# Spreading the vector engine's side work of a graph network's preparation stage over more steps

## The chip, the cores and the metric

The kernel runs on one core of one Trainium2 chip. The metric is the device time of the whole kernel in microseconds; lower is better. Times inside the kernel are microseconds from the start of the profiled span.

## The reference

Two graph layers over N = 6250 nodes with 256 features and E = 206250 edges, sorted by destination:

```python
deg_isqrt = max(segment_sum(1, dst), 1) ** -0.5
h = relu(layernorm(x))
agg = segment_sum(edge_weight * h[src], dst)                    # first sweep over the edges
y = relu(batchnorm((agg + eps * h) @ w1.T)) @ w2.T * deg_isqrt
x = x + relu(batchnorm(y)) + h
h = relu(layernorm(x))
x = x + segment_sum(messages(h[src], edge_attr_4, edge_attr_10), dst) / 4   # second sweep
```

Since the product with w1 is linear, the kernel takes it ahead of the first sweep: it gathers rows of g = h @ w1.T.

## The kernel before

`build` calls six stages one after the other: `prepare`, `sweep_one`, `second_product`, `between`, `sweep_two`, `output`. Each is a block in which all engines run their own programs and meet at the end. The change is in `prepare` alone.

**The pipeline of `prepare`.** It walks over PAIRS = 25 pairs of node tiles (256 nodes each), one step per pair. In step i:

- the sync engine (SP) issues the load of x (L348, four buffers), then some tables in steps 0 and 3 to 6 (`tables`), then the store of xh of step i - 2 (L323) and of g of step i - 4 (L318). The load of step i stands behind the store of xh of step i - 3, which waits for GpSimd;
- the vector engine (DVE) takes the statistics (L265 to L270, `variance`), waits for ScalarE's root (L285), forms the factors (L276, L278, `norm_factors`), copies the transposed h of step i - 1 out of PSUM (L377, `hT_out`), and then does what `aside(i)` holds for this step;
- ScalarE takes the root, applies layernorm and relu (L518), copies g of step i - 2 out (L500) and the transposed g of step i - 3 (L506);
- TensorE transposes h (L543), multiplies step i - 1 by w1 (L554), transposes g of step i - 2 (L566);
- GpSimd adds x and h (L620).

**The side work, `aside(i)`.** While the pairs go by, the vector engine works out, for each group of 512 edges, which nodes they reach. The destinations lie in DST_TILES = 4 tiles of 128 x 512. For tile k there are three pieces: a cast to float (L395), a select and a chunk minimum (L398, L400), three small reductions (L402 to L404). Then come six blocks that stand once each: the diagonals of spans and minima (L407 to L415); the diagonals of the fourth tile and the split of source numbers (L419 to L431); reading the spans that TensorE has spread over all partitions (L436 to L450); window positions (L457 to L464 and `windows`); the dense part's bases (L467 to L479); the round counts and relative positions (L482 to L491). Nearly every operation is followed by a wait for its own end (`link`).

The pieces are tied to steps by `at(i, n)`, which holds only when i is a Python number. So all steps with side work have to be written out ahead of the loop: the vector engine's steps 0 to 15 are, 16 to 23 are a loop of two turns with four steps each, and 24 follows.

TensorE spreads the spans with two pairs of matmuls (L586, L587 behind its step 7, and L581, L582 behind its step 10) into banks 6 and 7. The first waits for the diagonals (`col_ready`), the second also for the vector engine's reading of the first (`spans_read`); the vector engine waits for both in turn (`spread`).

**The sweeps.** `sweep_one` and `sweep_two` loop over groups of 512 edges; GpSimd gathers their rows with indirect DMAs (L758 and L1159), 128 rows each, TensorE sums them. Their vector engine programs are loops of 23 and 25 turns.

Of the kernel before, what the change touches and what calls it, by code (L numbers as in the profile page):

```python
# [48 lines left out]
PAIRS = -(-N // (2 * P))  # L49
# [12 lines left out]
NEIGHBOURS = 16.0  # L62
DST_TILES = -(-RUNS // P) + -(-DENSE_SB // P)
DENSE_TILE = DST_TILES - 1
assert DENSE_TILE * P >= RUNS and DENSE_SB <= P and DST_TILES * P >= SB
TILE_ROWS = tuple(min(P, RUNS - P * k) for k in range(DENSE_TILE)) + (DENSE_SB,)

# [220 lines left out]
def prepare(nc, m, w, x, idx1_rows, dst_rows):  # L288
# [4 lines left out]
    with ctx:  # L293
# [71 lines left out]
        def _(dve):  # L365
# [24 lines left out]
            def aside(i):  # L390

                for k in range(DST_TILES):
                    if at(i, k + 1):
                        dve.wait_ge(dst_in[k], 16)
                        link(nc.vector.tensor_copy(m.dst_f[:, k, :], m.dst_f[:, k, :].bitcast(i32)))  # L395
                    chunks = [v[:, k, :].rearrange("p (j e) -> p j e", j=J) for v in (m.dst_f, m.dst_z)]
                    if at(i, k + 2):
                        link(nc.vector.scalar_tensor_tensor(m.dst_z[:, k, :], m.dst_f[:, k, :], float(FAR),  # L398
                                                            m.dst_f[:, k, :], ALU.is_lt, ALU.mult))
                        link(nc.vector.tensor_reduce(m.colmin8[:, k, :], chunks[0], AX.X, ALU.min))  # L400
                    if at(i, k + 3):
                        nc.vector.tensor_reduce(m.colmin[:, k:k + 1], m.colmin8[:, k, :], AX.X, ALU.min)  # L402
                        link(nc.vector.tensor_reduce(m.colspan8[:, k, :], chunks[1], AX.X, ALU.max))
                        link(nc.vector.tensor_reduce(m.colspan[:, k:k + 1], m.colspan8[:, k, :], AX.X, ALU.max))  # L404
                if at(i, DST_TILES + 3):
                    dve.wait_ge(constants, 3)
                    nc.vector.tensor_tensor(m.colspan8[:, :, :], m.colspan8[:, :, :], m.colmin8[:, :, :], ALU.subtract)  # L407
                    link(nc.vector.tensor_tensor(m.colspan[:, :], m.colspan[:, :], m.colmin[:, :], ALU.subtract))
                    for k in range(DST_TILES):
                        for diag, col in ((m.diag_span, m.colspan), (m.diag_min, m.colmin)):  # L410
                            last = nc.vector.tensor_scalar(diag[:, P * k:P * (k + 1)], m.ident[:, :], col[:, k:k + 1],
                                                           None, ALU.mult)
                    last.then_inc(col_ready, 1)
                    quarters = m.ident[:, :].rearrange("p (s q n) -> p s n q", s=2, n=W)
                    link(nc.vector.tensor_reduce(m.stacked[:, :].rearrange("p (s n) -> p s n", s=2), quarters, AX.X, ALU.add))  # L415
                if at(i, DST_TILES + 4):
                    dve.wait_ge(small_in, 16 * 2)

                    nc.vector.tensor_scalar_mul(m.fc2[:, :], m.fc2[:, :], SILU_NORM / HID ** 0.5 / NEIGHBOURS ** 0.5)  # L419
                    for diag, col in ((m.diag_span8, m.colspan8), (m.diag_min8, m.colmin8)):  # L420
                        last = nc.vector.tensor_tensor(
                            diag.rearrange("p (j n) -> p j n", j=J), m.ident[:, :].unsqueeze(1).to_broadcast([P, J, P]),
                            col[:, DENSE_TILE, :].unsqueeze(2).to_broadcast([P, J, P]), ALU.mult)
                    last.then_inc(col_ready, 1)
                    dve.wait_ge(src_in, 16)
                    nc.vector.tensor_scalar(m.low_i, m.src_i, P - 1, None, ALU.bitwise_and)
                    link(nc.vector.tensor_scalar(m.high_i, m.src_i, 7, None, ALU.logical_shift_right))
                    nc.vector.tensor_copy(m.lo[:, 0:ALL_CHUNKS], m.low_i)
                    nc.vector.tensor_copy(m.lo[:, ALL_CHUNKS:], m.low_i[:, 0:CHUNKS])
                    nc.vector.memset(m.code[:, ALL_CHUNKS:], 0.0)  # L430
                    link(nc.vector.tensor_copy(m.code[:, 0:ALL_CHUNKS], m.high_i))  # L431
                if at(i, DST_TILES + 5):
                    dve.wait_ge(spread, 1)
                    dve.wait_ge(constants, 5)

                    nc.vector.tensor_reduce(m.spanmax[:, :], spans[:, 0:DST_TILES * P], AX.X, ALU.max)  # L436
                    runs, dense = bases[:, 0:RUNS], bases[:, P * DENSE_TILE:P * DENSE_TILE + DENSE_SB]
                    by_turn = m.base_bc[:, 0:TURNS1 * TURN1].rearrange("p (i u) -> p i u", u=TURN1)
                    whole = TURNS1 * GATHERED
                    nc.vector.memset(m.base_bc[:, REAL_SB:], 0.0)  # L440
                    nc.vector.tensor_scalar_min(m.base_bc[:, TURNS1 * TURN1:REAL_SB], runs[:, whole:], float(NPAD - W))
                    nc.vector.tensor_scalar_min(by_turn[:, :, 0:GATHERED], runs[:, 0:whole].rearrange("p (i u) -> p i u", u=GATHERED),
                                                float(NPAD - W))
                    nc.vector.tensor_scalar_min(by_turn[:, :, GATHERED:], dense.rearrange("p (i u) -> p i u", u=DENSE),
                                                float(NPAD - W)).then_inc(spans_read, 1)
                    nc.vector.memset(m.window[:, :], 0.0)
                    places = m.deg_lo[:, 0:2 * W].rearrange("p (s n) -> p s n", s=2)
                    link(nc.vector.tensor_tensor(places, m.stacked[:, :].rearrange("p (s n) -> p s n", s=2),
                                                 m.iota0[:, :].unsqueeze(1).to_broadcast([P, 2, W]), ALU.mult))
                    link(nc.vector.tensor_reduce(m.in_quad[:, :], m.deg_lo[:, 0:2 * W], AX.X, ALU.add))  # L450
                if at(i, DST_TILES + 6):
                    by_turn = m.base_bc[:, 0:TURNS1 * TURN1].rearrange("p (i u) -> p i u", u=TURN1)
                    to_turn = m.window[:, 0:TURNS1 * GROUPS1].rearrange("p (i q) -> p i q", q=GROUPS1)
                    for a in range(SLOTS):
                        part = slice(W * a, W * (a + 1))
                        n = len(range(a, TURN1, SLOTS))
                        nc.vector.tensor_scalar(to_turn[part, :, 0:n], by_turn[part, :, a::SLOTS], m.in_quad[part, 0:1], None, ALU.add)  # L457
                        last = nc.vector.tensor_scalar(m.window[part, TURNS1 * GROUPS1:], m.base_bc[part, TURNS1 * TURN1 + a:REAL_SB:SLOTS],
                                                       m.in_quad[part, 0:1], None, ALU.add)
                    link(last)  # L460
                    nc.vector.tensor_scalar_add(m.window_end[:, :], m.in_quad[:, :], float(NPAD - W))
                    dve.wait_ge(rel_in, 16)
                    rel = m.rel[:, :, :].rearrange("p t j -> p (t j)")
                    link(nc.vector.tensor_copy(rel, rel.bitcast(i32)))  # L464
                    windows(nc, m, link)
                if at(i, DST_TILES + 7):
                    nc.vector.memset(m.base8_f[:, 0:CHUNKS], 0.0)  # L467
                    dve.wait_ge(spread, 2)
                    link(nc.vector.tensor_scalar(m.passed, m.thresh, m.spanmax[:, 0:1], None, ALU.is_le))
# [8 lines left out]
                    to = m.base8_f[:, CHUNKS:].rearrange("p (i v j) -> p i v j", v=DENSE, j=J)  # L478
                    last = nc.vector.tensor_scalar_min(to, chunk[0:1], float(NPAD - WD))  # L479
                    link(last)  # L480
                if at(i, DST_TILES + 8):
                    link(nc.vector.tensor_scalar(m.thresh, m.thresh, m.spanmax[:, 0:1], None, ALU.is_le))  # L482
                    link(nc.vector.tensor_reduce(m.rounds_f[:, 0:1], m.thresh, AX.X, ALU.add))
                    nc.vector.tensor_scalar_add(m.rounds_i[0:1, :], m.rounds_f[0:1, :], 1.0)
# [5 lines left out]
                    code = m.code[:, 0:ALL_CHUNKS]  # L490
                    link(nc.vector.scalar_tensor_tensor(code, code, float(WD), m.rel8[:, :], ALU.mult, ALU.add))  # L491

            node_pairs(dve, step, peeled=16, unroll=4)
            hT_out(PAIRS - 1, 0, False)

        @block.scalar
# [38 lines left out]
        def _(pe):  # L535
# [34 lines left out]
            def step(i, u, s, first):  # L570
# [3 lines left out]
                    multiply(i - 1, 1 - b, first or at(i, 2))  # L574
                if not first:
                    transpose_g(i - 2, b, at(i, 2, 3))
                if at(i, DST_TILES + 6):
                    pe.wait_ge(col_ready, 2)
                    pe.wait_ge(spans_read, 1)
                    pe.sem_inc(mark_pe, 1)  # L580
                    nc.tensor.matmul(spans[:, :], m.ones[:, :], m.diag_span8, start=True, stop=True)  # L581
                    nc.tensor.matmul(bases[:, :], m.ones[:, :], m.diag_min8, start=True, stop=True).then_inc(spread, 1)  # L582
                if at(i, DST_TILES + 3):

                    pe.wait_ge(col_ready, 1)
                    nc.tensor.matmul(spans[:, 0:DST_TILES * P], m.ones[:, :], m.diag_span, start=True, stop=True)  # L586
                    nc.tensor.matmul(bases[:, 0:DST_TILES * P], m.ones[:, :], m.diag_min, start=True, stop=True).then_inc(spread, 1)  # L587
# [1134 lines left out]
```

## Time and profile before

| | us |
|---|---|
| median of 3 runs | 3931.99 |
| lowest, highest | 3930.17, 3934.01 |
| the profiled execution | 3935.59 |
| its span | 3933.8 |
| vector engine busy | 1876.9 (48%) |
| GpSimd busy | 2807.4 (71%) |

The span is the time from the first to the last instruction of the profiled execution; its own time is 1.79 us longer. In a row of the page behind the "|" stand the busy time of the group, the mean length of one in ns, and after the next "|" the idle time of the engine just ahead of them, and what ended it. In a row of a timeline, "[0.94 <-DMA rows<-in_x]" means that the engine was idle for 0.94 us and a DMA that loads x ended it. DVE is the vector engine, ACT ScalarE, PE TensorE, POOL GpSimd, SPq the sync engine's queue.

### The profile page before, as it was taken

To read this page: it belongs to the slowest core of one execution; us is meant where nothing else is said; L and a number is where in the kernel's file an instruction comes from. 1 tells how busy PE (TensorE), PEld (TensorE's weight loads), DVE (VectorE), ACT (ScalarE), POOL (GpSimd) and SP (SyncE) were. 2 spreads that over 40 slices of the span, in tenths; PEclk is the share of its full clock that TensorE was granted. 3 is DMA by queue.
4 is the path that set the end of the run, shared out by engine and by line. 5 is a ranking of instruction groups with operands and counts; after the bars stand their busy time and mean duration, and the time that the engine had idled before them with its cause. 6 is when DMAs were issued, how large, how long until landed. Compare 5 with 4: busy or idle time off the path is not lost. (4 is left out here: it accounts for less than half of the span.)

```text
span 3933.8 us, 63262 instructions
## 1 busy us (share of the span) xinstructions
PE 3067.9 (78%) x14734; PEld 2072.3 (53%) x14734; DVE 1876.9 (48%) x5907; ACT 776.5 (20%) x2151; POOL 2807.4 (71%) x2819
## 2 busy tenths in 40 slices
PE   6788888888788887448777777777777777777778
PEld 5555656555565555225555555555555555554457
DVE  7444444444444444564444444444444444444443
ACT  4321221212212121251111111111111111111110
POOL 2677777777777777337777777777777777777771
PEclk9988989899998898657888888878887778788889
DMA  5433333333333333443333333333333333333335
GB/s 173 130 102 102 103 103 102 102 103 102 103 103 102 103 102 103 151 143 108 107 106 107 107 105 107 106 106 107 106 108 106 107 107 107 106 107 106 107 106 161
DMA packets 234571, 435.77 MB, mean 111 GB/s; under 512 B 89399, under 2 KB 140667, under 8 KB 234406
## 3 DMA queue, kind: packets, MB, share of 16 engines
q0 software_dynamic: 132672, 362.46, 31.3%
q1 hardware_dynamic: 95226, 66.48, 5.8%
q10 hardware_dynamic: 6636, 6.40, 0.5%
q8 instruction: 15, 0.25, 0.0%
q14 instruction: 22, 0.18, 0.0%
HBM read 402.49 MB, written 32.64 MB: 111 GB/s over the span
## 5 line engine op out<-in xcount | busy, mean ns | idle before, releaser
L1159 POOL DMA_INDIRECT rows<-h_tab,idx x1612 | 1609.4, 998 | 497.0 <-issue 438.1
L1190 PE MATMUL bank<-rows,work 128*128 128x256 f32 x3232 | 1081.9, 494 | 459.8 <-DMA rows<-h_tab,idx 457.2
L758 POOL DMA_INDIRECT rows<-g_tab,idx x1152 | 1129.3, 980 | 359.5 <-issue 349.1
L1190 PEld LDWEIGHTS bank<-rows,work 128*128 128x128 f32 x3232 | 763.2, 248 | 665.9 <-issue 535.4
L1255 DVE TENSOR_TENSOR scratch<-scratch,fc 128x256 f32<-128x256 f32 x406 | 173.7, 428 | 901.5 <-ACT scratch L1216 900.7
L779 PE MATMUL bank<-big,work 128*120 128x256 f32 x2254 | 533.8, 387 | 0.3
L779 PEld LDWEIGHTS bank<-big,work 128*120 128x120 f32 x2254 | 397.5, 183 | 67.0
L1226 ACT ACTIVATE work<-bank 128x64 f32<-128x64 f32 x404 | 90.5, 224 | 1612.9 <-PE bank L1190 1612.9
L769 PE MATMUL bank<-big 128*128 128x294 f32 x920 | 337.7, 494 | 59.2 <-DVE big L961 58.2
L1170 PE MATMUL bank<-scratch 40*128 40x256 f32 x812 | 321.9, 480 | 7.8 <-PEq L1462 7.3
L1247 DVE TENSOR_TENSOR work<-work,scratch 128x512 f32<-128x512 f32 x405 | 280.8, 693 | 72.7 <-DVE work L1241 72.7
L961 DVE TENSOR_SCALAR big<-iota_d,cols 128x294 f32<-128x294 f32 x460 | 203.1, 451 | 194.3 <-PE bank L769 174.4
L1205 PE MATMUL bank<-ident,work 128*128 128x128 f32 x1616 | 276.4, 297 | 15.8
L1205 PEld LDWEIGHTS bank<-ident,work 128*128 128x128 f32 x1616 | 182.4, 149 | 181.7 <-issue 181.7
L769 PEld LDWEIGHTS bank<-big 128*128 128x128 f32 x920 | 167.7, 215 | 207.4 <-issue 196.7
L880 ACT ACTIVATE work<-bank 128x294 f32<-128x294 f32 x460 | 208.8, 454 | 338.9 <-PE bank L769 332.1
L803 PE MATMUL bank<-rows,sel 128*32 128x256 f32 x2304 | 162.6, 400 | 97.7 <-DMA rows<-g_tab,idx 90.2
L1170 PEld LDWEIGHTS bank<-scratch 40*128 40x128 f32 x812 | 138.7, 213 | 187.8 <-issue 186.6
L874 ACT ACTIVATE scratch<-bank 128x256 f32<-128x256 f32 x144 | 55.3, 384 | 831.8 <-PE bank L803 831.8
L986 DVE TENSOR_TENSOR big<-big,scratch 128x12 f32 x480 | 83.4, 174 | 217.4 <-issue 92.2
L975 DVE TENSOR_TENSOR big<-big,bank 128x64 f32 x288 | 63.9, 222 | 254.9 <-issue 123.2
L1216 ACT ACTIVATE scratch<-bank 128x256 f32<-128x256 f32 x406 | 156.1, 385 | 139.3 <-PE bank L1170 139.2
(184 smaller groups left out, 2480.8 us busy)
## 6 DMA issues: line engine op xcount, KB each, us to landing
rows<-h_tab,idx POOLq DMA_INDIRECT x1612, 2.8
rows<-g_tab,idx POOLq DMA_INDIRECT x1152
scratch<-in_emb_rows SPq DMA_DIRECT2D x101, 80.0 KB
xh_tab<-rows SPq DMA_DIRECT2D x25, 256.0 KB, 2.2
g_tab<-big SPq DMA_DIRECT2D x25, 256.0 KB, 2.4
big<-xh_tab SPq DMA_DIRECT2D x5, 1280.0 KB, 14.2
x_tab<-rows SPq DMA_DIRECT2D x25, 256.0 KB, 2.1
h_tab<-rows SPq DMA_DIRECT2D x25, 256.0 KB, 2.2
```

The lines of the kernel that those rows point to most:

```text
L758: pool.indirect_dma_start(out=m.rows[:, a, j, :], out_offset=None, in_=m.g_tab, in_offset=bass.IndirectOffsetOnAxis(ap=m.idx[:, q, J * a + ...
L769: nc.tensor.matmul(looked_up[c % 2], m.dense_lo[:, c, :], m.dense_sel[:, c % 2, :], start=True, stop=True).then_inc(build_ready, 1)
L779: last = nc.tensor.matmul(dense, m.dense_a[:, t, :], m.g_res[:, t, :], start=(t == 0), stop=(t == NTILES - 1))
L803: last = nc.tensor.matmul(sums[at0:at0 + W], m.sel0[:, v % SLOTS, j, :], m.rows[:, v % SLOTS, j, :], start=(k == 0), stop=(k == 1))
L880: nc.scalar.activation(m.dense_a[:, :, WD * c:WD * (c + 1)], looked_up[c % 2].rearrange("p (t n) -> p t n", n=WD), ACT.Copy).then_inc(a_sb, 1)
L961: nc.vector.tensor_scalar(m.dense_sel[:, c % 2, :], m.iota_d[:, :], m.cols[:, 0, c:c + 1], m.cols[:, 1, c:c + 1], ALU.is_equal, ALU.mult). ...
L1159: pool.indirect_dma_start(out=m.rows[:, a, j, :], out_offset=None, in_=m.h2_tab, in_offset=bass.IndirectOffsetOnAxis(ap=m.idx[:, q, J * a ...
L1170: nc.tensor.matmul(hidden, m.emb[0:J * EMB, h, P * a:P * (a + 1)], m.fc1[0:J * EMB, :], start=True, stop=True).then_inc(hid_ready, 1)
L1190: last = nc.tensor.matmul(sums[b], m.sel[:, b, j, :, :].rearrange("p c n -> p (c n)"), m.rows[:, a, j, :], start=(j == 0), stop=(j == J - 1))
L1205: last = nc.tensor.transpose(m.ps[2 + b][:, P * k:P * (k + 1)], m.agg_sb[:, b, MUL * col:MUL * (col + 2)], m.ident[:, :])
L1247: nc.vector.tensor_tensor(m.sel[:, b], m.maskf[:, b].unsqueeze(2).to_broadcast([P, J, 4, W]), c.unsqueeze(3).to_broadcast([P, J, 4, W]), A ...
L1255: nc.vector.tensor_tensor(hid, hid, m.fc2[:, :].unsqueeze(1).to_broadcast([P, J, HID]), ALU.mult).then_inc(weighed, 1)
```

## The change

The pieces of tile k stand in steps 2k + 1, 2k + 2, 2k + 3 instead of k + 1, k + 2, k + 3. The six blocks stand in steps 10, 12, 14, 16, 18, 20 instead of 7 to 12. The pairs of span matmuls stand behind TensorE's steps 11 and 16 instead of 7 and 10. The vector engine's steps are all written out, without the loop. The operations themselves are the same.

```diff
+SPAN_STEP = 2 * DST_TILES + 2
...
                 for k in range(DST_TILES):
-                    if at(i, k + 1):
+                    if at(i, 2 * k + 1):
...
-                    if at(i, k + 2):
+                    if at(i, 2 * k + 2):
...
-                    if at(i, k + 3):
+                    if at(i, 2 * k + 3):
...
-                if at(i, DST_TILES + 3):
+                if at(i, SPAN_STEP):
...
-                if at(i, DST_TILES + 4):
+                if at(i, SPAN_STEP + 2):
...
-                if at(i, DST_TILES + 5):
+                if at(i, SPAN_STEP + 4):
...
-                if at(i, DST_TILES + 6):
+                if at(i, SPAN_STEP + 6):
...
-                if at(i, DST_TILES + 7):
+                if at(i, SPAN_STEP + 8):
...
-                if at(i, DST_TILES + 8):
+                if at(i, SPAN_STEP + 10):
...
-            node_pairs(dve, step, peeled=16, unroll=4)
+            for i in range(PAIRS):
+                step(i, i % 4, i // 4, i < 2)
             hT_out(PAIRS - 1, 0, False)
...
-                if at(i, DST_TILES + 6):
+                if at(i, SPAN_STEP + 6):
                     pe.wait_ge(col_ready, 2)
                     pe.wait_ge(spans_read, 1)
...
-                if at(i, DST_TILES + 3):
-
+                if at(i, SPAN_STEP + 1):
                     pe.wait_ge(col_ready, 1)
```

## Rows read from the trace of the kernel before

**Rows 1.** The page: span, engines' busy time, the gathers of both sweeps.

```profile
span 3933.8 us, 63262 instructions
...
PE 3067.9 (78%) x14734; PEld 2072.3 (53%) x14734; DVE 1876.9 (48%) x5907; ACT 776.5 (20%) x2151; POOL 2807.4 (71%) x2819
...
L1159 POOL DMA_INDIRECT rows<-h_tab,idx x1612 | 1609.4, 998 | 497.0 <-issue 438.1
...
L758 POOL DMA_INDIRECT rows<-g_tab,idx x1152 | 1129.3, 980 | 359.5 <-issue 349.1
```

**Rows 2.** GpSimd's timeline (start us, us, engine, line, operation, idle before), first gather.

```profile
127.08 1.14 POOL L758 DMA_INDIRECT rows<-g_tab,idx  x1 [8.45 <-issue]
```

**Rows 3.** Vector engine's timeline: starts of the statistics, steps 2 to 24.

```profile
14.91 0.43 DVE L265 BATCH_NORM_STATS2 st<-big 128x6 f32<-128x256 f32 x1
...
40.93 0.43 DVE L265 BATCH_NORM_STATS2 st<-big 128x6 f32<-128x256 f32 x1
...
46.59 0.43 DVE L265 BATCH_NORM_STATS2 st<-rows 128x6 f32<-128x256 f32 x1
...
52.99 0.43 DVE L265 BATCH_NORM_STATS2 st<-rows 128x6 f32<-128x256 f32 x1
...
57.91 0.43 DVE L265 BATCH_NORM_STATS2 st<-big 128x6 f32<-128x256 f32 x1
...
79.88 0.43 DVE L265 BATCH_NORM_STATS2 st<-rows 128x6 f32<-128x256 f32 x1
...
82.35 0.42 DVE L265 BATCH_NORM_STATS2 st<-big 128x6 f32<-128x256 f32 x1
...
85.17 0.42 DVE L265 BATCH_NORM_STATS2 st<-big 128x6 f32<-128x256 f32 x1
...
89.03 0.43 DVE L265 BATCH_NORM_STATS2 st<-rows 128x6 f32<-128x256 f32 x1 [0.94 <-DMA rows<-in_x]
...
104.75 0.42 DVE L265 BATCH_NORM_STATS2 st<-rows 128x6 f32<-128x256 f32 x1
...
113.91 0.43 DVE L265 BATCH_NORM_STATS2 st<-rows 128x6 f32<-128x256 f32 x1 [0.24 <-DMA rows<-in_x]
```

**Rows 4.** GpSimd's timeline: the addition of step 13.

```profile
83.15 1.27 POOL L620 TENSOR_TENSOR rows<-rows 128x512 f32<-128x512 f32 x1 [6.12 <-ACT rows L518]
```

**Rows 5.** The sync engine's queue: the store of step 13, the load of step 16.

```profile
84.58 0.38 SPq L323 DMA_DIRECT2D xh_tab<-rows  x1
...
86.34 0.39 SPq L348 DMA_DIRECT2D rows<-in_x  x1
```

**Rows 6.** Vector engine's timeline: pieces of the side work, steps 1 to 3.

```profile
14.45 0.43 DVE L395 CAST scratch<-scratch 128x512 f32<-128x512 int32 x1 [3.78 <-DMA scratch<-in_dst_rows]
...
17.38 0.68 DVE L398 SCALAR_TENSOR_TENSOR scratch<-scratch 128x512 f32<-128x512 f32 x1
...
18.82 0.93 DVE L395 CAST scratch<-scratch 128x512 f32<-128x512 int32 x1
...
22.25 0.15 DVE L402 TENSOR_REDUCE colmin<-colmin 128x1 f32<-128x4 f32 x1
...
23.22 1.66 DVE L398 SCALAR_TENSOR_TENSOR scratch<-scratch 128x512 f32<-128x512 f32 x1
```

**Rows 7.** GpSimd's timeline: the addition of step 2.

```profile
18.19 1.28 POOL L620 TENSOR_TENSOR rows<-big,rows 128x512 f32<-128x512 f32 x1 [5.56 <-ACT rows L518]
```

**Rows 8.** Vector engine's timeline: the reciprocals of steps 13 and 14.

```profile
81.46 0.17 DVE L276 RECIPROCAL rstd<-std 128x2 f32<-128x2 f32 x1 [0.43 <-ACT std L285]
...
84.29 0.17 DVE L276 RECIPROCAL rstd<-std 128x2 f32<-128x2 f32 x1 [0.80 <-ACT std L285]
```

**Rows 9.** TensorE's timeline: span matmuls of step 7, then step 8.

```profile
47.54 1.02 PE L586 MATMUL bank<-scratch,ones 128*128 128x512 f32 x2
...
49.93 0.63 PE L543 MATMUL bank<-ident,rows 128*128 128x128 f32 x4 [0.51 <-ACT rows L518]
...
52.12 0.60 PE L566 MATMUL bank<-ident,big 128*128 128x128 f32 x4
```

## The prediction

> **What bounds the kernel now.** I read the page first. Of the profiled span, the gathers that GpSimd issues for the two sweeps take 1609.4 + 497.0 and 1129.3 + 359.5 us, busy time and the idle time before them, together 3595 of 3933.8 us, and nearly all of that idle time is its own issue [rows 1]. So both sweeps run at GpSimd's pace, one gather after the other. The change is all in the stage ahead of them, which ends where the first gather starts, at 127.08 us [rows 2]. A gain or loss in the stage moves everything behind it by the same amount, and can be no more than a few of those 127 us.
>
> Next I read the timeline of the vector engine in the stage, by the starts of its statistics (L265), one per step. I call the start of step i D(i). Step 2 starts at 14.91, step 7 at 40.93, step 13 at 79.88, step 21 at 104.75, step 24 at 113.91 [rows 3]. In steps 2 to 12, where the side work stands, the engine runs nearly without a gap: 64.97 us for eleven steps, 5.9 each. In steps 13 to 23 it needs 34.03 us for eleven, 3.09 each, and part of its idle time ends with x arriving (0.94 us ahead of step 16, [rows 3]). So the stage has two bounds, one after the other: first the vector engine's own work, then something with a three-step reach.
>
> That something shows in one chain of step 13. ScalarE's normalised rows release GpSimd's addition at 83.15, the queue stores xh at 84.58 and can only then issue the load for step 16, at 86.34; its statistics start at 89.03 [rows 4, 5]. From D(13) to D(16) this ring takes 9.15 us, 3.05 per step, while the vector engine's own bare step is 2.47 us (79.88 to 82.35). Side work does not lengthen the ring, because it stands behind the factors and hT in its step. So a bare step in the second half has some 0.6 us in which the vector engine waits, and side work put there is partly free. This is where the change can gain.
>
> **The change, part by part.** (1) Steps 0 and 1 stay as they are: the first cast still stands in step 1 and still waits for its rows, which end its wait at 14.45 [rows 6]. D(2) stays 14.91.
>
> (2) The four tiles' side work, now in steps 2 to 6, goes to steps 2 to 9. Its pieces: a cast 0.46 (14.45 to 14.91), the select with the chunk minimum 1.44 (17.38 to 18.82), the three small reductions 0.97 (22.25 to 23.22) [rows 6]. Steps 2 to 6 hold three casts, four selects with minimum and four sets of reductions: 1.38 + 5.76 + 3.88 = 11.0. With five bare steps, 12.35, that is 23.4, and the trace shows 26.02 (14.91 to 40.93). The missing 2.65 us is overlap with GpSimd's addition: the cast at 18.82 takes 0.93 instead of 0.43 because the addition that started at 18.19 runs to 19.46, and the select at 23.22 takes 1.66 instead of 0.68 [rows 6, 7]. After the change the even steps hold the select and minimum right behind hT, from D + 2.47 to D + 3.91; GpSimd's addition starts at D + 3.3 (83.15 against 79.88), when the select is over, so nothing is lost. The odd steps 3, 5 and 7 hold the reductions and then a cast, which would start at D + 3.44, just behind GpSimd's start, and then ends with it: some 0.97 us more each, 2.9 in all. Taken against 2.65 this is 0.25 us worse. If the cast comes in just ahead of GpSimd the 2.9 us goes away; both ends stay for the range.
>
> (3) The six heavy blocks move from steps 7 to 12 to steps 10, 12, 14, 16, 18 and 20, and keep their contents and order inside the step, so the overlap inside them stays too. Between them stand bare steps 11, 13, 15, 17, 19.
>
> (4) So before, steps 1 to 12 hold all side work and D(13) is 79.88, and after, steps 1 to 20 hold the same. The vector engine needs eight more bare steps in that stretch, 8 x 2.47 = 19.76. Is it the bound all the way? Three steps together always hold a heavy block; the lightest such trio is bare, the block now in step 9, bare: 2.47 + 4.92 (52.99 to 57.91, [rows 3]) + 2.47 = 9.86, above the ring's 9.15. So yes, by 0.7 us at the tightest place.
>
> (5) One cost comes back. Behind a bare step the next step is longer, because ScalarE is still in its previous step when the variance is ready: the reciprocal waits 0.80 in step 14 against 0.43 in step 13 [rows 8], and step 14 takes 2.82 (82.35 to 85.17) against 2.47. Every heavy block from step 12 on now follows a bare step: 12, 14, 16, 18, 20, five times 0.36 = 1.8 us.
>
> (6) The span matmuls on TensorE. They move from the end of its steps 7 and 10 to those of 11 and 16. What they wait for comes from the vector engine's steps 10, 12 and 14, all finished when TensorE gets there, so no wait is added. The pair of step 7 ran from 47.54, with the following transposes starting at 49.93 after 0.51 idle: at most 1.9 us [rows 9]. In step 11, a short one, this makes TensorE late by about 2 us for the next transposes; but step 12 is 6.8 us long (6.40 as step 8 now, 46.59 to 52.99, and 0.36) and a TensorE step takes 2.8 (49.93 to the end of L566 at 52.72, [rows 9]), and the consumers of these results, hT in the next vector step and the evictions one step on, come more than 2 us later. I cost it at nothing; without this cover it would be 1.9 us, once. The second pair stands in a long step and its reader two steps on.
>
> (7) The DMA queue's program is unchanged. The early table loads then meet vector steps of 3.9 to 4.9 us instead of 5.2; each x load of that part is issued three steps ahead, more than 11 us, and I cost it at nothing.
>
> (8) The vector engine's loop over steps 16 to 23 becomes straight code. I give it nothing: the two places where the loop turns, ahead of steps 16 and 20, show waits for x and no separate cost.
>
> (9) Behind step 20. D(21) after = 79.88 + 19.76 + 0.25 + 1.80 = 101.69, before 104.75: 3.06 us earlier. Then steps 21 to 24 are as steps 13 to 16 are now, bare steps behind a heavy block: 9.15 us (79.88 to 89.03). Before they took 9.16 (104.75 to 113.91). So step 24, the stage's end and the end of the span are 3.06 us earlier. In other words: bare steps 13 to 20 took 24.87 us, they now cost the vector engine 19.76, which is 5.11 gained, and 2.05 is given back.
>
> **Sum.** The profiled execution took 3935.59 us, span 3933.8, and becomes 3932.5, span 3930.7. It lies 3.60 above the median of the runs, 3931.99, so the median becomes **3928.9 us**, 0.08% less. What a measurement of this kernel can tell from no change is about 0.2%, 7.9 us, so this is "the same".
>
> **The rivals.**
> A. *Deeper gain.* The casts slip in ahead of GpSimd (2.9 us less) and ScalarE's lag does not show (1.8 less): 3928.9 - 4.7 = 3924.2. For it: the cast misses by only 0.1 us. Against: the 0.36 is seen in step 14, and every heavy step that follows a bare one has the same neighbours.
> B. *The ring holds anyway, so the change brings nothing.* Issue to use of x took 2.69 us at step 16 (86.34 to 89.03). If the loads meet more stores and the ring grows with them, the bare steps cost what steps 13 to 20 cost now on average, 3.11 (24.87 over eight), instead of 2.47: five times 0.64 = 3.2, gain gone, 3932.1. Against: that average stands among short steps only, and the long steps leave the queue and the DMA engines time.
> C. *Slower.* The stage's vector code grows by four straight steps, and the loops of the sweeps behind it stand elsewhere. If every turn of those, 23 and 25, then lost time at its jump, it would fall on 48 places; from 0.23 us each that is not covered (11.0 over 48: the 3.1 gained and 7.9 more), the kernel is slower by over 0.2%, and at 0.5 us it gives 3928.9 + 24 = 3953. Against: GpSimd sets the pace there with its own issue, and the vector engine is busy less than half of the span (1876.9 us, 48%, [rows 1]), so such a loss lies beside other work. The Trainium skill ("Runtime: NRT & Kernel Launch", Instruction fetch mechanics) says that a taken branch whose target is outside the two pages held forces a fetch before execution goes on, and that kernels therefore prefer full unrolling. By that rule the unrolled stage would save two such stalls as well. At steps 16 and 20 the trace shows no stall that is not ended by x, so neither the sum nor its bounds take anything from it.
>
> **How the numbers follow.** Forecast (1 to 5 us gained) 0.70; A 0.11; B 0.13, with the case that TensorE's lateness adds its 1.9 us; C 0.06, of which 0.04 beyond 0.2%. The range goes from A (3924) to B with half of the runs' spread of 3.84 us (3933.5). Faster by over 0.2% would need more than 7.9 us out of the stage, more than A: 0.04. Slower 0.04, the same 0.92.
>
> **What would show it.** Right: D(2) at 14.91; D(10) near 48.6 (14.91 + 8 x 2.47 + 11.0 + 2.9); casts of steps 3, 5 and 7 at 0.9 us or more; reciprocals of steps 12, 14, 16, 18, 20 waiting 0.80; D(21) near 101.7 and no x wait between steps 10 and 20; first gather near 124.0. Wrong: waits for x ahead of bare steps (B), waits for TensorE at L377 or L500 behind step 11 (part 6), or a gather part of the span that differs from before by more than a few us (C).

## The result and the profile after

| | us |
|---|---|
| changed kernel, median of 4 runs | 4003.55 (3999.55 to 4009.36) |
| kernel before, median of 4 runs | 3933.0 (3930.17 to 3937.01) |
| ratio, 95% interval | 1.0175 (1.0162 to 1.0188) |
| profiled execution, its span | 3999.55, 3997.4 |

The change makes the kernel 1.75% slower, some 70 us, where 0.08% faster was forecast. (The ratios and their intervals are estimates of their own, and not the quotients of the two medians.) The stage that was changed did what the sum said. The loss is in the stage behind it, in which no line differs.

The vector engine's timeline of the changed kernel, the starts of the statistics of steps 2, 10, 13, 21 and 24 (lines are one higher than before, since the change adds one):

```profile
14.92 0.43 DVE L266 BATCH_NORM_STATS2 st<-big 128x6 f32<-128x256 f32 x1
...
48.55 0.43 DVE L266 BATCH_NORM_STATS2 st<-big 128x6 f32<-128x256 f32 x1
...
63.49 0.43 DVE L266 BATCH_NORM_STATS2 st<-rows 128x6 f32<-128x256 f32 x1
...
101.92 0.43 DVE L266 BATCH_NORM_STATS2 st<-rows 128x6 f32<-128x256 f32 x1
...
110.58 0.43 DVE L266 BATCH_NORM_STATS2 st<-rows 128x6 f32<-128x256 f32 x1 [0.43 <-DMA rows<-in_x]
```

Forecast were 14.91, 48.6, about 101.7 for step 21, and 110.85 for step 24. Against [rows 3] step 21 is 2.83 us earlier and step 24 3.33. The lag of ScalarE behind a bare step and the casts that end with GpSimd's addition are there too, here the reciprocal of step 12 and the cast of step 3:

```profile
22.27 1.40 DVE L396 CAST scratch<-scratch 128x512 f32<-128x512 int32 x1
...
58.65 0.17 DVE L277 RECIPROCAL rstd<-std 128x2 f32<-128x2 f32 x1 [0.81 <-ACT std L286]
```

GpSimd's timeline gives the end of the stage, 3.35 us ahead of [rows 2]:

```profile
123.73 1.21 POOL L759 DMA_INDIRECT rows<-g_tab,idx  x1 [8.48 <-issue]
```

Then the gathers. The view of one source line shows when the first and the last gather of the first sweep start and what GpSimd waited for. Before:

```profile
L758 POOL DMA_INDIRECT rows<-g_tab,idx x1152: 952/960/1582, 127.1 to 1606.4; - x192
its engine sat idle before it (us, times) until:
  issue: 349.1, 1118
  PE bank L803: 10.4, 34
```

After:

```profile
L759 POOL DMA_INDIRECT rows<-g_tab,idx x1152: 951/957/1613, 123.7 to 1674.6; - x192
its engine sat idle before it (us, times) until:
  issue: 337.8, 1082
  PE bank L804: 84.2, 70
```

From the first to the last gather it took 1479.3 us, and now 1550.9, 71.6 more. GpSimd's waits for TensorE, which frees the rows, went from 10.4 to 84.2 us. The second sweep did not change (2099.4 before, 2094.4 after, from its first to its last gather; 2094.8 to 2100.8 in the runs below). So 71.6 us lost in the first sweep, 3.35 gained ahead of it and 5.0 in the second sweep make 63.3, of the 63.6 us between the two profiled spans.

Who was late? The vector engine's waits during the first sweep, before and after (columns: in total, times, longest):

```profile
DVE big L961 <- issue: 14.4, 22, 0.7
```

```profile
DVE big L962 <- issue: 72.9, 22, 3.5
```

L961 is the first instruction of a turn of the loop over 23 turns, which returns to its start 22 times. "issue" means that nothing in the profile held the engine. It took 0.65 us per return before and takes 3.31 now. TensorE multiplies what this line writes, and waits longer for it, before and after:

```profile
PE bank L769 <- DVE big L961: 58.2, 186, 4.7
```

```profile
PE bank L770 <- DVE big L962: 123.2, 165, 4.6
```

As far as these waits show it, the delay goes from the vector engine to TensorE and from there, by the buffers that come free later, to GpSimd. From the starts of L961's first instruction behind the returns, a turn took 61.8 us before and takes 65.0 now (200.19 to 1497.66 and 200.23 to 1564.47 us, 21 turns). The timeline of the changed kernel at the first return; 3.52 us pass between the last instruction of one turn and the first of the next:

```profile
196.50 0.21 DVE L999 TENSOR_TENSOR deg_hiw<-deg_hi,bank 128x50 f32<-128x50 f32 x1
200.23 0.78 DVE L962 TENSOR_SCALAR big<-iota_d,cols 128x294 f32<-128x294 f32 x2 [3.52 <-issue]
```

And part 3 of the page lists what fetches instructions, before and after (queue, kind, packets, MB):

```profile
q14 instruction: 22, 0.18, 0.0%
```

```profile
q14 instruction: 132, 1.08, 0.1%
```

There are 110 packets more, five for each of 22 returns, of (1.08 - 0.18) / 110 MB = 8.2 KB each. Between 300 and 1500 us, inside the sweep, the kernel before shows none, the changed one 94. Five packets for each return of the vector engine's loop mean that its code is fetched again at every turn. That q14 carries this engine's code is read from this count, and from the runs below, in which the vector engine's program alone gets more or fewer instructions.

### The profile page after: what moved, and what is told of

Read it like the earlier page. It is cut to its first block and busy times, and to the rows that moved or that the text cites. A ratio compares the mean times of both kernels' runs of the same rounds, so it can differ in the third digit from the quotient of the medians.

```text
span 3997.4 us, 63248 instructions
## 1 busy us (share of the span) xinstructions
PE 3061.7 (77%) x14734; PEld 2067.3 (52%) x14734; DVE 1882.8 (47%) x5907; ACT 775.8 (19%) x2151; POOL 2810.9 (70%) x2819
## 3 DMA queue, kind: packets, MB, share of 16 engines
q14 instruction: 132, 1.08, 0.1%
## 5 line engine op out<-in xcount | busy, mean ns | idle before, releaser
L976 DVE TENSOR_TENSOR big<-big,bank 128x64 f32 x288 | 63.9, 222 | 245.7 <-issue 114.7
```

## Experiments

The theory: the loop of the first sweep is the same, but it starts at another place. In the assembled program of the vector engine, where an instruction takes 64 bytes, it ran from instruction 383 to 728 and now from 415 to 760, 346 instructions: the changed steps and the loop written out put 32 more ahead of it. (These places are counted in the assembled program and not in the profile.) The main rival: something that the moved side work, the longer straight code or the matmuls' new places leave behind. Added instructions that do nothing are increments of a semaphore that nobody waits for, at the end of the vector engine's program for the stage, where it idles for 6.7 us. In what follows the *shift* is the number of instructions by which the loop stands behind its place in the kernel before.

**Shift 32 without the change** (`e1`)

```diff
             hT_out(PAIRS - 1, 0, False)
+            for _ in range(32):
+                dve.sem_inc(mark_d, 1)
```

> The kernel before with 32 semaphore increments added to the vector engine's program at the end of the preparation stage, behind its last copy of h, where it idles for 6.7 us. Nothing else. They shift all vector code behind them by as many instructions as the change does (32). Theory (position of the code): the first sweep's loop loses about 3 us at each of its 22 returns, as in the changed kernel; 3995 to 4005 us, wait ahead of L961 at the start of a turn about 3.3 us instead of 0.65, over 100 instruction packets on q14. Rival (something that the moved side work leaves behind, or the semaphores and banks of the stage): the same as before, 3933 us, 22 packets. Second rival (removing the loop in the stage costs by itself): the same as before, too.

Measured: 4001.52 us, ratio 1.0185 (1.0168 to 1.0202); 133 packets, first gather at 127.2. Its wait at the returns:

```profile
DVE big L963 <- issue: 72.2, 22, 3.7
```

So 32 instructions more ahead of the loop give the whole loss, with no step of the stage altered.

**The loop written out, side work left alone** (`e2`, shift 29)

```diff
-            node_pairs(dve, step, peeled=16, unroll=4)
+            for i in range(PAIRS):
+                step(i, i % 4, i // 4, i < 2)
```

> The kernel before with its side work where it stood, only the vector engine's loop in the preparation stage written out (29 instructions more ahead of the sweeps). Position theory: slow like the changed kernel, 3995 to 4007 us, since 29 is nearly 32, with the first gather at about 127 us as before. Rival (the moved side work is to blame): 3933 us.

Measured: 4007.88 us, 0.9 above the expected range, ratio 1.0193 (1.0176 to 1.0210), 133 packets. Its first gather stands at 129.55, 2.5 us later than expected: bare steps at the ring's pace took longer in this profile (last section).

**The change with the loop at shift 128** (`e3`): as in the first diff, with 96 increments.

> The changed kernel with 96 semaphore increments added in the same place, so that the vector code of the sweeps stands 128 instructions behind where it stood in the kernel before. Position theory: the loop again lies within the blocks that the engine holds, no refetch, and the gain of the stage shows: 3929 us (3926 to 3933), q14 about 22 packets. Rival (each added instruction makes it worse, or the moved side work is to blame): 4003 us or more.

Measured: 3933.59 us, where at most 3933 was expected, ratio 1.0004 (0.9994 to 1.0013), 23 packets:

```profile
q14 instruction: 23, 0.19, 0.0%
```

The 70 us are gone, with more instructions than in the slow kernel. The first gather stands at 127.60, 3.87 us later than in the changed kernel, so the stage's gain does not show. Two parts make this up. The increments overran the idle time: the vector engine idles for 9.03 us at the end of the stage instead of 6.69, 2.34 more. And step 24 started at 112.09 instead of 110.58, 1.51 us later, though no line ahead of it differs: the bare steps vary by as much from profile to profile (last section).

**The change with the loop at shift 80** (`e4`, 48 increments)

> The changed kernel with 48 semaphore increments in the same place: the loop of 346 instructions starts 80 behind the place in the kernel before. Position theory with blocks of 256 instructions of which two are held: still spread over three blocks, so slow, 4000 to 4008 us. If blocks were of 64 or fewer instructions, or the loss came from an odd alignment within a small block, it would be about 3930 us.

Measured: 3962.94 us, ratio 1.0084 (1.0067 to 1.0101). The refetch is there in full, 133 packets, but it costs less than half. The time was outside what I expected, and it shows that the price is no fixed one: the wait at the returns is as long (74.0 us, longest 3.5), yet GpSimd's waits for TensorE are 53.9 us and not 84.2, and a turn takes 63.1 us (200.44 to 1526.19, 21 turns) instead of 65.0. Another wait of the vector engine looks longer:

```profile
DVE big L978 <- issue: 205.9, 137, 3.1
```

In the changed kernel it is 114.7 us, 97 times, for the same line. But that line's waits for TensorE went down at the same time, from 111.3 us (47 times) to 15.1 (7 times). All its waits together are 226.0 us there and 221.0 here, and 235.3 in the kernel before. So this row by itself shows no further fetch: the waits are much the same in sum, put down to another cause. It does not say where the 40 us between the two slow kernels come from.

**The increments hidden** (`e5`, shift 128): three in each of 24 steps, in the wait for ScalarE's root, and 24 at the end.

```diff
                 variance(nc, m, dve, moments, var_ready, mark_d, i, b, x_t[u])
+                for _ in range(3 if i < PAIRS - 1 else 0):
+                    dve.sem_inc(mark_d, 1)
...
+            for _ in range(24):
+                dve.sem_inc(mark_d, 1)
```

> The changed kernel with the same 96 added increments, but three in each of the vector engine's first 24 steps, behind the variance, where it waits 0.43 us or more for ScalarE's root, and 24 at the end of the stage. In the run with all 96 at the end the first gather started at 127.60 instead of 123.73: they cost 3.9 us beyond the idle time there and took the stage's gain away. Position theory: placed here they are hidden, first gather at 123.7 to 125, no refetch, 3928 to 3930 us, 0.999 of before. Rival: 3933 us if they are not hidden.

Measured: 3937.62 us against 3935.37, ratio 0.9998 (0.9989 to 1.0007), 23 packets, first gather at 125.89. No refetch, as expected, but the time and the first gather missed: 3928 to 3930 and 123.7 to 125 were expected. Step 24 starts at 112.34. The stage's gain does not show in the time.

**The loop of the stage kept** (`e6`, shift 2)

```diff
-                if at(i, SPAN_STEP + 2):
+                if at(i, SPAN_STEP + 1):
...
-                if at(i, SPAN_STEP + 10):
+                if at(i, SPAN_STEP + 5):
...
-            for i in range(PAIRS):
-                step(i, i % 4, i // 4, i < 2)
+            node_pairs(dve, step, peeled=16, unroll=4)
```

> The changed kernel with the vector engine's loop over steps 16 to 23 kept: the four tiles' pieces spread over steps 1 to 9 as in the change, the six blocks in steps 10 to 15 one after the other, span matmuls behind TensorE's steps 10 and 13. The vector code ahead of the sweeps is only 2 instructions longer than before. Position theory: no refetch. Stage: three bare steps more ahead of step 16 instead of three at the ring's pace, 9.15 - 7.41 - 0.25 = 1.5 us gained, 3930 to 3932 us, first gather near 125.6. Rival (spreading the side work itself harms the sweeps): about 4000 us.

Measured: 3934.42 us against 3935.37, ratio 0.9996 (0.9987 to 1.0005), 22 packets, first gather at 126.52. The gain of the stage was 0.56 us in this profile instead of 1.5, and is not measurable; the time lies above the 3930 to 3932 that were expected. The rival falls: side work spread out and matmuls moved, without the shift, lose nothing.

**Which blocks?** (`e7`, shift 196, 164 increments)

> The changed kernel with 164 increments at the end of the stage: the first sweep's loop starts 196 instructions behind its place in the kernel before. Tells two sizes of block apart. If the engine holds two blocks of 256 instructions, the loop of 346 fits into two of them here: no refetch, about 23 packets, 3929 + 11 for the increments (0.11 us each beyond the idle time) = 3940 us. If it holds four blocks of 128 and fetches one ahead, the loop touches four here (it fits only where it touches three): refetch at each turn, over 100 packets, 3970 to 4020 us.

Measured: 3973.62 us, ratio 1.0094 (1.0076 to 1.0113), 134 packets. Two blocks of 256 would have held the loop here: a loop of 346 fits into them at 512 - 346 + 1 = 167 places in a row of every 256, and such a row that holds the shifts 0 and 128 and leaves out 16 (next run) runs on from 128 past 196. That reading falls, the other stands.

**Step or slope?** (`e8`, shift 16, 16 increments in the kernel before)

> The kernel before with 16 increments at the end of the stage. Position theory: the loss is a step and no slope, so the time is either 3933 us with 22 packets or above 3960 with more than 100, and nothing between; which of the two tells where within the 32 the edge lies. Rival (a slope, each added instruction costs): about 3965 us with half of the packets.

Measured: 3985.69 us, ratio 1.0125 (1.0106 to 1.0143), and 132 packets, the full number. So refetching is a step, between shift 2 and 16, and the time behind it varies with the place.

**The other side of the good places** (`e9`, shift 112, and `e10`, shift 88; 80 and 56 increments)

> The changed kernel with 80 increments at the end of the stage: the loop starts 112 instructions behind its place in the kernel before. Theory: blocks of 128, four held, one of them fetched ahead, so a loop of 346 stays where it touches three blocks, for 39 of 128 places. Shifts of 0, 2 and 128 stayed and 16 did not, so places from -23 to +2 around a multiple of 128 must stay: 112 is -16, no refetch, about 22 packets, 3930 to 3936 us. Rival (only the very places 0 and 128 are good, some finer alignment): more than 100 packets, 3970 to 4010 us.

> The changed kernel with 56 increments: shift 88, that is -40, one side outside the 39 places: refetch, over 100 packets, between 3960 and 4005 us by where in the turn the fetches fall. If it is fast, the run of good places is longer than 39 and the blocks or the number held are not as I say.

Measured: `e9` 3932.53 us against 3936.02, ratio 0.9986 (0.9975 to 0.9997), 23 packets; `e10` 3966.78 us, ratio 1.0077 (1.0048 to 1.0106), 133 packets. Packets and times are as expected. In `e9` the first gather stands at 124.22 us, 2.86 ahead of the kernel before, and the vector engine idles for 7.20 us at the end of the stage, 0.5 more than without increments. It is the one run here that keeps the stage's gain nearly whole and has no refetch.

All of them by shift; the last column is the time from the first to the last gather of the first sweep in the profile:

| shift | kernel | q14 packets | first sweep, us |
|---|---|---|---|
| 0 | before | 22 | 1479.3 |
| 2 | e6 | 22 | 1481.7 |
| 16 | e8 | 132 | 1525.0 |
| 29 | e2 | 133 | 1552.5 |
| 32 | after, e1 | 132, 133 | 1550.9, 1549.5 |
| 80 | e4 | 133 | 1511.3 |
| 88 | e10 | 133 | 1513.4 |
| 112 | e9 | 23 | 1482.6 |
| 128 | e3, e5 | 23, 23 | 1474.4, 1481.3 |
| 196 | e7 | 134 | 1510.1 |

What is shown: the loss depends on where the loop stands in the vector engine's program and on nothing else that the change does; refetching is all or nothing; the good places repeat. What is worked out from it: blocks of 128 instructions (128 x 64 bytes = 8.2 KB, the packet's size), four of them held, one of which is fetched ahead. A loop of 346 touches only three blocks at 3 x 128 - 346 + 1 = 39 places of 128. It then stays where it touches three, and where it touches four, the block ahead drives out the first, and each turn fetches five, which is the number of packets per return. All twelve kernels fit, but the profile shows no block, only packets. The second sweep's loop, 268 instructions in the assembled program, was refetched in none of them: behind 1700 us the profiles show 8 to 10 packets on q14. Why a shift of 32 costs 71 us and one of 80 only 32 stays open.

## Why the prediction was wrong

**Parts 1 to 5 and 9, the stage.** The mechanism was right: D(21) at 101.9 against 101.7, the casts at 1.4 us, the 0.8 us waits of the reciprocals, no wait for x between steps 10 and 20. The size is right too, 3.35 us measured at the end of the stage against 3.06, but that it agrees so closely is in part luck. In the six profiles with this same stage (the changed kernel, e3, e4, e7, e9, e10) step 21 starts at 101.7 to 102.4, but step 24 at 110.56 to 112.11, and in the three with the old one (the kernel before, e1, e8) at 113.91 to 115.42: one pair of profiles could have shown anything from 1.8 to 4.9 us.

**Part 6, the matmuls, and part 7, the loads.** Nothing came of either, as costed: the pair behind step 11 put the next transposes off to 61.81 us, and up to step 20 the vector engine did not wait for TensorE and ScalarE did so for 0.2 us.

**Part 8, the loop written out.** Here the prediction failed: "I give it nothing". It weighed what the loop costs where it stands and not what its removal does to the code behind it. With it failed the premise that a gain or loss in the stage "can be no more than a few of those 127 us": the 71.6 us were lost behind the stage, in the first sweep's loop. The written-out loop was also the main part of the 32 instructions: alone it makes 29 of them (e2).

**Rival C.** This is what happened, and it got 0.06. It named the place (the sweeps' loops behind longer code) and the point from which it decides. Two things in it were wrong. The price was guessed at 0.5 us for 48 places; it is 3.25 us (71.6 over 22 returns) in the first sweep, and nothing in the second, whose loop is not refetched. 48 counts every turn of both loops. And the argument against it, that "such a loss lies beside other work", did not hold. GpSimd sets the pace with its own issue, but only as long as it is given free buffers for the rows. Its waits for TensorE were 34 in number and 0.3 us at the most before, so at these places it was only just supplied in time; that is no sign of slack. A vector engine that is busy for 48% can still be late once per turn. The delay at the return, 3.31 - 0.65 = 2.66 us, makes 58.5 of the 71.6 us over 22 returns; the rest was not traced. Nor does such a delay always go through whole: in e4 it is 2.71 us and the sweep loses 1.45 per return (32.0 over 22). The mean busy share says nothing about this; how far the release of a buffer lies ahead of its use might have said more, but was not measured here.

**The rule on branches.** The Trainium skill ("Runtime: NRT & Kernel Launch", Instruction fetch mechanics) says that a taken branch to a place outside what is held forces a fetch before execution goes on. The trace agrees: 3.31 us at each return with refetch, 0.65 without. The same section gives two blocks of 16 KiB held by most engines. In total the runs agree with that, if four packets of 8.2 KB are held. In the size of a block they differ: the packets are of 8.2 KB, and at shift 196 the loop would have stayed within two blocks of twice that size and was refetched. I used the rule only to ask whether the stage would save two stalls. The row that bore on the sweeps stood in the profile of the kernel before: 22 packets in the whole run, so its loops were held, and a change of their place could end that.

**Rivals A and B.** The traces speak against both: the casts of steps 3, 5 and 7 took 1.38 to 1.40 us and the reciprocals behind bare steps waited 0.8 (A has neither), and no bare step up to step 20 waited for x (B needs that). The times tell little: with the refetch taken out, the change is at 1.0004 (e3), 0.9998 (e5) and 0.9986 (e9, 0.9975 to 0.9997). The 3 us are less than half of the 7.9 named as what a measurement can tell. e9, which keeps the stage's gain, is 3.5 us faster by the medians, as the forecast's 3.06 would have it, but its interval leaves 1 out only just, and it is the best of three. The upper end of the range was also added up wrong: 3932.1 and half of 3.84 make 3934.0, not 3933.5; for a time of 4003 us this changes nothing.

## What to carry to other kernels

Whether the vector engine's loop was fetched once or at every turn hung on its place in the program, and by the working above on its length. Whoever adds or removes instructions anywhere ahead of it in the same engine's program, even in another stage, must look at the instruction packets in part 3 of the page and at the "issue" wait ahead of the loop's first instruction, before and after. If the packets jump by several per turn, move the loop by a few dozen instructions (here 80 increments in idle time, or keeping an earlier loop) before judging the change itself. And an engine that paces a stage by its own issue may be supplied only just in time, as GpSimd was here: look for its waits on the others, however short, before calling their delays covered.

## What the runs showed of the hardware

- When its loop of 346 instructions is refetched, the vector engine is idle for 3.3 us at the return instead of 0.65 (the changed kernel; 3.28 in e1), and five packets of 8.2 KB are fetched per return.
- The same refetch costs the kernel from 31 to 73 us in 22 returns, by the place of the loop (e7 and e2, first sweep against the 1479.3 us of the kernel before). The good places range from 1474.4 to 1482.6 us.
- With 96 semaphore increments at the end of the stage the vector engine idles there for 9.03 us (e3), with 164 for 15.34 (e7): 0.094 us each, and not the 0.11 with which e7 was reckoned. 80 made it 7.20 (e9), and 48 left it at 6.70 (e4), so some 70 are free there.
- Bare steps of the preparation stage, at the ring's pace, vary from one profile to the next: from the start of step 13 to that of step 24 it took 34.0 us in the kernel before, and 34.8, 35.3 and 36.5 in e1, e8 and e2 with the same work there (in e2 written out without the loop, which may be part of it), while the stretch bound by the vector engine (steps 2 to 13) repeats to 0.1 us: 64.97, 64.95, 64.95 and 64.96.
